# Two-layer decoder on one core: a norm, the loads and the splitting of a linear attention joined with its projections, an int8 conversion moved to ScalarE, and ternary weights handled in halves

## The diff under test

It has three parts. The ternary weights are handled in halves of 2048 columns, and what the averaging pass throws away is written as int8. The norm of the causal attention, the loads, the splitting and the projections become one program without loops: loads are issued at its start (key weights, four context chunks, value and query weights, then the small feature blocks), the key products come first, with norms, splits and transposes between them, then the value products, then the queries. The int8 conversion goes from GpSimd to ScalarE, in pieces of 2048 columns: eight among the tiles of the norm ahead of the last sublayer, four in the steps 4 to 7 of that sublayer.

```diff
 class Ternary:
-    CH, CW = 4, 1024
+    CH, CW = 2, 2048
...
 def project_and_norm(...):
-                if ffw is not None:
-                    for m in range(2):
-                        pool.wait_ge(ffw.w_in[m], 16)
-                        nc.gpsimd.tensor_copy(ffw.W[:, m], ffw.Wi[:, m].bitcast(I8)).then_inc(ffw.cast, 1)
...
+                if ffw is not None:
+                    ffw.convert(act, t)
...
-        project_and_norm(c, "cao", None, 0, None, None, last)
-def split_parts(c, name, items, blocks):
...
-                project_linear(c, C, X, W, KP, Q, Vt)
+                project_linear(c, C, X, W, K, KP, Q, V, Vt, BD, FD)
...
+    TURN_AT, XHIGH_AT, XLOW_AT = 6, 7, 8
+    SPLIT_AT = {0: 3, 1: 4, 2: 5, 3: 6, 4: 7}
+    NORM_AT = {3: 5, 4: 6, 5: 7, 6: 8, 7: 9}
...
+        @block.sync
+        def _(sp):
+            for x in range(NP - 1):
+                sp.dma_start(piece(x)[0], source(x)).then_inc(p_in[x], 16)
+            sp.wait_ge(cleared, 1)
...
         @block.tensor
+            for x in range(KX):
+                feature(x)
+                if 0 <= x - TURN_AT < TT:
+                    turn(x - TURN_AT)
+            for s in range(CT):
+                value(s)
+            for x in range(KX, KX + QX):
+                feature(x)
...
         @block.scalar
+            for t in range(3):
+                root_of(t)
+            for x in range(3):
+                part_high(x)
+            for x in range(KX):
+                feature_high(x)
+                if x in SPLIT_AT:
+                    part_high(SPLIT_AT[x])
+                for t, at in NORM_AT.items():
+                    if at == x:
+                        root_of(t)
+                if 0 <= x - XHIGH_AT < TT:
+                    x_high(x - XHIGH_AT)
...
         @block.vector
+            for t in range(3):
+                measure(t)
+            for t in range(3):
+                finish(t)
+            for x in range(3):
+                part_low(x)
+            for x in range(KX):
+                feature_low(x)
+                if x in SPLIT_AT:
+                    part_low(SPLIT_AT[x])
+                for t, at in NORM_AT.items():
+                    if at == x:
+                        measure(t)
+                        finish(t)
+                if 0 <= x - XLOW_AT < TT:
+                    x_low(x - XLOW_AT)
...
 class FfnWeights:
+    PIECES = 4
+    CW = DT * I // PIECES
...
+    def convert(self, act, x):
+        m, part = x // self.PIECES, slice(x % self.PIECES * self.CW, (x % self.PIECES + 1) * self.CW)
+        act.wait_ge(self.w_in[m], 16)
+        self.nc.scalar.copy(self.W[:, m, part], self.Wi[:, m].bitcast(I8)[:, part]).then_inc(self.cast, 1)
...
 def int8_ffn(c, last):
-            pool.wait_ge(ffw.w_in[2], 16)
-            nc.gpsimd.tensor_copy(W[2], ffw.Wi[:, 2].bitcast(I8)).then_inc(ffw.cast, 1)
...
+                if 4 <= n < 4 + FfnWeights.PIECES:
+                    ffw.convert(act, 2 * FfnWeights.PIECES + n - 4)
...
-        junk = early.enter_context(nc.sbuf_tensor("tw_junk", [P, Ternary.CW], BF16))
+        junk = early.enter_context(nc.sbuf_tensor("tw_junk", [P, Ternary.CW], I8))
```

More of the change, by code:

```diff
@@ L2116, in linear_cross_attention @@
             Vt = V[:].rearrange("p (t h c) -> p t h c", t=CT, h=HP)
-            BDf = K[:, 3 * DT * D:3 * DT * D + 2 * HG * FD].rearrange("p (m n) -> p m n", m=2)
             BD = csb("BD", [P, 2, 2, HG * FD], BF16)
@@ L2156, in linear_cross_attention, with project_linear @@
         project_and_norm(c, "lxo", AT, DT, Wo, c.row("l1x_bo"), last, ffw=ffw)
-def project_linear(c, C, X, W, KP, Q, Vt):
+def project_linear(c, C, X, W, K, KP, Q, V, Vt, BD, FD):
     nc = c.nc
@@ L2163, in project_linear @@
     NK, NQ = T2 // 512, T // 512
-    NS = NK + NQ
-    VT = CT // DT
-    with st:
-        bank = ps("bank", [P, 8, D])
-        made, high, low, v_ok, v_out, ones_ok = (sem(n) for n in ("made", "high", "low", "v_ok", "v_out", "ones"))
-        block = st.enter_context(nc.Block())
[L2170 to L2176, removed]
+    KX, QX = NK * DT, NQ * DT
@@ new lines, in project_linear, with piece, source @@
+    WQ, WK, WV = 0, 1, 2
+    NP = 3 + NK + 1
+    BLOCKS = 2 * HG
+    TURN_AT, XHIGH_AT, XLOW_AT = 6, 7, 8
+    SPLIT_AT = {0: 3, 1: 4, 2: 5, 3: 6, 4: 7}
+    NORM_AT = {3: 5, 4: 6, 5: 7, 6: 8, 7: 9}
+    with st:
+        stats, mv, std = sb("stats", [P, TT, 6]), sb("mv", [P, TT, 2]), sb("std", [P, TT])
+        bank, pt = ps("bank", [P, 6, D]), ps("t", [P, 2, DT, P])
+        aggregated, root, inverted, normed, turned, x_hi, x_lo = (
+            sem(n) for n in ("aggregated", "root", "inverted", "normed", "turned", "x_hi", "x_lo"))
+        measured, cleared, part_hi, part_lo, made, high, low, v_ok, v_out, ones_ok = (
+            sem(n) for n in ("measured", "cleared", "part_hi", "part_lo", "made", "high", "low", "v_ok", "v_out", "ones"))
+        p_in = [sem(f"p_in{n}") for n in range(NP)]
+        block = st.enter_context(nc.Block())
+        stage_k = K[:, 0:DT * D].rearrange("p (k n) -> p k n", k=DT)
+        stage_vq = Q[:].rearrange("p a k t -> p (a k t)").bitcast(F32).rearrange("p (m k n) -> p m k n", m=2, k=DT)
+        stage_c = V[:, 0:DT * T2].rearrange("p (k t) -> p k t", k=DT)
+        stage_b = K[:, DT * T2 - 2 * HG * FD:DT * T2].rearrange("p (m n) -> p m n", m=2)
+        weight = lambda n: c.dram[n].rearrange("(k p) n -> p k n", p=P)
+        csrc = c.dram["ctxT"].rearrange("(k p) t -> p k t", p=P)
+        chunk = lambda n: slice(n * 512, (n + 1) * 512)
+        def piece(x):
+            if x == 0:
+                return stage_k, W[:, WK, 0], W[:, WK, 1]
+            if x <= NK:
+                return stage_c[:, :, chunk(x - 1)], C[:, 0, :, chunk(x - 1)], C[:, 1, :, chunk(x - 1)]
+            if x <= NK + 2:
+                m = (WV, WQ)[x - NK - 1]
+                return stage_vq[:, x - NK - 1], W[:, m, 0], W[:, m, 1]
+            return stage_b, BD[:, 0], BD[:, 1]
+        def source(x):
+            if x == 0:
+                return weight("l1x_wk")
+            if x <= NK:
+                return csrc[:, :, chunk(x - 1)]
+            return weight(("l1x_wv", "l1x_wq")[x - NK - 1])
@@ L2178, in _ @@
         @block.gpsimd
         def _(pool):
+            nc.gpsimd.memset(stage_b, 0.0).then_inc(cleared, 1)
+            pool.wait_ge(part_lo, 1 + NK)
             nc.gpsimd.memset(Vt[:, :, :, 2 * HD:2 * HD + 2], 1.0).then_inc(ones_ok, 1)
+        @block.sync
[3 more added lines that the diff above has]
+            sp.wait_ge(cleared, 1)
+            for m, n in enumerate(("l1x_wqf", "l1x_wkf")):
+                for j in range(HG):
+                    sp.dma_start(stage_b[j * HD:(j + 1) * HD, m, j * FD:(j + 1) * FD], c.dram[n]).then_inc(p_in[NP - 1], 16)
@@ L2182, in _, with dst, bias, feature @@
+        def dst(part, x):
+            if x < KX:
+                return KP[:, part, x % DT, chunk(x // DT)]
+            return Q[:, part, (x - KX) % DT, chunk((x - KX) // DT)]
+        def bias(x):
+            return c.col("l1x_bk" if x < KX else "l1x_bq", x % DT)
         @block.tensor
         def _(pe):
[L2184 to L2193, removed]
+            def feature(x):
+                if x >= 4:
+                    pe.wait_ge(low, x - 3)
+                if x < KX:
+                    pe.wait_ge(part_lo, 2 + x // DT)
+                else:
+                    pe.wait_ge(part_lo, NP - 1)
+                    pe.wait_ge(x_lo, TT)
+                src, m, n = (C, WK, x // DT) if x < KX else (X, WQ, (x - KX) // DT)
+                g = x % DT
+                part_product(nc, bank[:, x % 4, :], lambda p, k: W[:, m, p, k, g * P:(g + 1) * P],
+                             lambda q, k: src[:, q, k, chunk(n)], DT).then_inc(made, 1)
+            def value(s):
+                pe.wait_ge(part_lo, 2 + NK)
+                if s >= 2:
+                    pe.wait_ge(v_out, s - 1)
+                part_product(nc, bank[:, 4 + s % 2, :], lambda p, k: C[:, p, k, s * P:(s + 1) * P],
+                             lambda q, k: W[:, WV, q, k, :], DT).then_inc(v_ok, 1)
+            def turn(t):
+                pe.wait_ge(normed, t + 1)
+                if t >= 2:
+                    pe.wait_ge(x_lo, t - 1)
+                for f in range(DT):
+                    mm = nc.tensor.transpose(pt[:, t % 2, f, :], c.X[:, t, f * P:(f + 1) * P], c.ident[:])
+                mm.then_inc(turned, 1)
+            for x in range(KX):
[6 more added lines that the diff above has]
+                feature(x)
@@ L2195, in _, with root_of, part_high @@
         @block.scalar
         def _(act):
[L2197 to L2200, removed]
+            def root_of(t):
+                act.wait_ge(aggregated, t + 1)
+                nc.scalar.activation(std[:, t:t + 1], mv[:, t, 1:2], ACT.Sqrt, bias=c.eps[:, 0:1]).then_inc(root, 1)
+            def part_high(x):
+                src, hi, lo = piece(x)
+                act.wait_ge(p_in[x], 16 * (BLOCKS if x == NP - 1 else 1))
```

(56 more changed lines are left out.)

## What the kernel has to compute

```python
x = _layernorm(x + _L0_attn_ref(x, ...))            # linear attention with decay
x = _layernorm(x + _L0_xattn_ref(x, ctx, ...))      # attention on int8 codes
x = _layernorm(x + _L0_ffn_ref(x, ...))             # 8 experts, ternary weights: sign-like rounding by mean |w|
x = _layernorm(x + _L1_attn_ref(x, ...))            # causal attention
x = _layernorm(x + _L1_xattn_ref(x, ctx, ctx, ...)) # linear attention, below
x = _layernorm(x + _L1_ffn_ref(x, ...))             # feed-forward with int8 weights

def _L1_xattn_ref(query, key, value, attention_mask, Wq, bq, Wk, bk, Wv, bv, Wqf, Wkf, Wo, bo):
    q = heads(query, Wq, bq, Sq); k = heads(key, Wk, bk, Sk); v = heads(value, Wv, bv, Sk)
    q_prime = relu(q @ Wqf.T); k_prime = relu(k @ Wkf.T) * attention_mask[:, None, :, None]
    kv = einsum('bhnf,bhne->bhfe', k_prime, v)
    qkv = einsum('bhmf,bhfe->bhme', q_prime, kv)
    ...
```

## Baseline

| | |
|---|---|
| median of three runs | 2269.61 us |
| profiled execution | 2268.59 us, span 2266.8 us |
| TensorE busy | 1729.4 us (76%) |
| VectorE busy | 1403.3 us (62%) |
| ScalarE busy | 1130.3 us (50%) |
| GpSimd busy | 281.2 us (12%) |
| absolute values of the ternary weights, ScalarE | 96 x 1056 ns |
| signs of the ternary weights, ScalarE | 96 x 1138 ns |

### One profiled run, no edit

One profiled execution on the slowest core, in us unless ns is written; L12 is line 12 of the kernel. 1 busy time (PEld: TensorE's weight loads), 2 busy tenths in 40 slices (PEclk: granted clock), 3 DMA queues, 4 the chain that ended last, 5 costly groups with the idle time before them and its releaser, 6 DMA issues. The chain is left out here.

```text
span 2266.8 us, 27930 instructions
## 1 busy us (share of the span) xinstructions
PE 1729.4 (76%) x9206; PEld 873.5 (39%) x9206; DVE 1403.3 (62%) x2740; ACT 1130.3 (50%) x2003; POOL 281.2 (12%) x227
## 2 busy tenths in 40 slices
PE   8976687456666666746755589999997299986998
PEld 4543233223333333332322244545553144762444
DVE  2666488767777777554534577878875523227545
ACT  1786488357777777314533367666763411111311
POOL 1120033300000000120102331222201100004000
PEclk9988798755555555668978699999998699797999
DMA  7477678568898888464764366565642300010001
GB/s 302 160 252 253 215 263 272 129 127 164 162 158 165 159 164 152 123 254 99 187 145 112 99 143 132 101 138 105 142 87 55 131 0 0 1 69 6 1 1 38
DMA packets 541154, 298.25 MB, mean 132 GB/s; under 512 B 465888, under 2 KB 491360, under 8 KB 535776
## 3 DMA queue, kind: packets, MB, share of 16 engines
q1 hardware_dynamic: 535520, 277.65, 50.0%
q0 software_dynamic: 5504, 18.94, 2.8%
HBM read 136.72 MB, written 45.90 MB: 81 GB/s over the span
## 5 line engine op out<-in xcount | busy, mean ns | idle before, releaser
L1156 DVE TENSOR_REDUCE sm_half<-sm_M 128x1 f32<-128x1536 f32 x128 | 224.8, 1757 | 84.7 <-PE sm_M L1113 84.5
L1113 PE MATMUL sm_M<-room 96*128 96x512 bf16 x384 | 184.1, 617 | 120.6 <-ACT sm_count L1182 91.5
L1182 ACT ACTIVATE sm_count<-sm_M,sm_bias,sm_qs 128x1536 int16<-128x1536 f32 x128 | 207.6, 1622 | 0.0
L1182 ACT ACTIVATE sm_count<-sm_F,sm_bias,sm_qs 128x512 int16<-128x512 f32 x128 | 99.5, 777 | 132.7 <-DVE sm_bias L1168 131.2
L1774 PE MATMUL ca_bank<-ca_WH,ca_XH 128*128 128x512 bf16 x384 | 147.4, 384 | 12.2 <-DVE ca_G L1943 12.2
L1131 PEld LDWEIGHTS sm_O<-room,sm_codeT 128*128 128x128 f16 x2048 | 106.7, 112 | 111.3 <-issue 101.8
L1774 PE MATMUL ca_bank<-ca_WL,ca_XH 128*128 128x512 bf16 x384 | 147.4, 384 | 0.0
L1774 PE MATMUL ca_bank<-ca_WH,ca_XL 128*128 128x512 bf16 x384 | 146.9, 383 | 0.0
L1895 ACT ACTIVATE ca_e<-ca_bank,ca_bia,ca_rq 128x128 f32<-128x128 f32 (+3 forms) x128 | 78.7, 615 | 118.4 <-DVE ca_bia L1957 117.8
L1121 PE MATMUL sm_F<-room 96*128 96x512 bf16 x128 | 76.6, 598 | 60.2 <-ACT sm_count L1182 60.2
L2383 PE MATMUL ff_bank<-fw_X,fw_W 128*128 128x512 f16 x512 | 113.4, 385 | 0.0
(11 more groups left out here) (387 smaller groups left out, 3712.0 us busy)
## 6 DMA issues: line engine op xcount, KB each, us to landing
ternary<-room SPq DMA_DIRECT2D x24, 1024.0 KB, 5.0
room<-in_l0f_g SPq DMA_DIRECT2D x8, 2048.0 KB, 10.4
room<-in_l0f_u SPq DMA_DIRECT2D x8, 2048.0 KB, 9.8
room<-in_l0f_d SPq DMA_DIRECT2D x8, 2048.0 KB, 10.8
fx_TW<-ternary SPq DMA_DIRECT2D x4, 3072.0 KB, 10.4
fx_TW<-ternary POOLq DMA_DIRECT2D x24, 512.0 KB, 4.5
room<-key_parts SPq DMA_DIRECT2D x48, 128.0 KB, 3.0
slot_out<-ex_out SPq DMA_DIRECT2D x23, 256.0 KB, 2.3
```

The source lines that it names most:

```text
L1113: mm = nc.tensor.matmul(pM[:, u % 2, q * 512:(q + 1) * 512], QS[:, u * P:(u + 1) * P], keys(u, FEW + q * 512), start=True, stop=True)
L1156: nc.vector.tensor_reduce(half[:, u, 0:1], pM[:, u % 2, :], AX.X, ALU.max).then_inc(m_max, 1)
L1182: nc.scalar.activation(count[:, u % 3, part], src, ACT.Exp, bias=bias[:, u:u + 1], scale=qs[:, u:u + 1], accum_out=esum[:, n, u:u + 1]).th ...
```

## Measured

Faster: a run takes 1.1% less time than it did.

The changed kernel takes 2242.97 us (median of four runs, 2238.60 to 2252.26) against 2268.09 us before; the ratio is 0.989 with a 95% interval of 0.9865 to 0.9915. The change makes the kernel faster by 25 us where 45 were forecast. The profiled execution took 2252.26 us, the slowest of the four, with a span of 2250.5 us.

A forecast was written before the change was run, and what follows sets the result against it. Nothing was taken to bound the kernel as a whole; each stage has its own limit. The terms summed as 2269.6 - 20 - 17 - 8 = 2224.6 us; predicted 2224 us, between 2208 and 2239.

The forecast's parts named there:

- the head start: Before the linear attention's projections: loads issued at about 1768 us, not 1785.15, let TensorE start some 32 us earlier.
- The first term: Stretch before the linear attention's projections: loads need not wait for the norm; 32 us earlier less 12 us, net 20 us.
- the 12 us given back: Among the key products: transposes (some 6 us) stand between them and VectorE has splits and norms among its remainders; 12 us off.
- its way to a slower kernel: Splits and norms hold each of 16 key products back 3 us (48 us), other gains off the path: 2286 us; chance 0.02.
- 17 us were forecast: Norm after the linear attention and feed-forward start: conversions on ScalarE remove both stalls; 10 + 7 = 17 us net.
- 8 us were forecast: Ternary weights: 96 passes become 48, saving some 30 us of ScalarE; transfers and VectorE close behind, so 8 us counted.

## Looking back

### Why the prediction was wrong: the head start was real, and an order of steps gave all of it back

The forecast was 2224 us, 45 us below the kernel before, as the sum of three terms. The kernel took 2242.97 us, 25 us below. Two terms hold, one of them shown in its own stretch more surely than in the whole time, and one is missing.

**The main cause: transposes that wait for the step they stand in.** The first term was 20 us from joining the norm, the loads, the splits and the projections of the linear attention: 32 us of head start for TensorE, less 12 us for transposes and VectorE's extra work among the key products. The head start came as forecast (the first product 13.3 us behind the norm's first statistic, 45.7 us before). The step that failed is the 12 us given back: it was 33 us, since the way from that statistic to the first product of the attention's core, the program behind the projections, took 153.8 us against 153.1. With the three old programs put back and the rest of the change kept, the kernel took 2242.03 us (154.2 us on that way), the same as the changed one, so the joining as written is worth nothing.

The reason can be read off the constants in the diff. One step is one key product on each of the three engines. TensorE transposes normed tile t behind key product t+6, into one of two buffers, and so needs tile t-2 to be done with. VectorE makes the remainder of tile t-2 in step (t-2)+8, which is t+6 again, and behind the remainder of that step's own key product. So TensorE finishes a product and then stands until ScalarE has copied it, VectorE has made its remainder and then that of the tile: six waits of 2.25 to 4.6 us, 17.8 us in all (in the two longest, a tile's norm on VectorE stands on that way as well). The products behind five of the waits were slow as well: 4.0 to 5.0 us in place of 2.75, some 8.5 us more together, with a granted clock of 0.77 over the stretch in which the waits fall (45 us), between the two levels of 1.2 and 2.4 GHz. Moving one constant, so that the tile's remainder is made one step sooner with no work added or removed, took the kernel to 2220.90 us, 22 us below; the waits fell to 2.3 us, every key product behind them showed 2.75 us at the granted clock of 1.00, and the way from the norm to the core took 128.6 us. So the 12 us are enough for an order in which no transpose waits for its own step: by the profiles such a joining is worth 24.5 us, with 8 given back. What had looked like VectorE's load was the order of the steps. The page "Perfetto Trace Analysis" of the Trainium skill (Optimization Strategy) says that a gap which repeats on the engine that should be busy can mean too few buffers. Here the gap repeated behind a two-deep buffer, and the same two buffers did once the release came a step earlier; a third buffer was not tried.

The prediction did see this direction: its way to a slower kernel had each of 16 products held back by 3 us. Such waits came true behind six products. It put them down to the splits and norms, gave the slower outcome a chance of 0.02, and did not ask which step each wait looks at.

**The conversion on ScalarE: right in its stretch.** 17 us were forecast for the norm ahead of the last sublayer and that sublayer's start, because GpSimd's casts held VectorE's operations (15.26 us for a tile's scaling, 7.01 us for a 128x16 product). In the profiles that window went from 64.7 to 45.6 us, and the two operations to 0.6 us and 176 ns. Four profiles with the casts on ScalarE show 45.6 to 46.1 us there, two with the casts on GpSimd 64.7 and 60.5 us. The whole time says less: with the conversion alone put back on GpSimd the median rose by 9.4 us, over four runs that spread over 23 us, while the ratio to the kernel before stayed at 0.989. So the stall is shown, and what its removal gives the kernel is known only as somewhere up to the 19 us of the window. The page "SBUF — State Buffer" of the Trainium skill (Who interferes with whom) states that VectorE and GpSimd share one pair of ports, which some of VectorE's operations need, that whichever issues first has it for a whole instruction, and that ScalarE never waits there. The trace agrees for the 128x16 product: it started 0.03 us behind the third cast and ended with it, after 7.01 us. For the scaling of 15.26 us the order does not fit: the profile shows it starting 1.0 us ahead of the casts that it ended with, though times on GpSimd are rough there.

**The halves of the ternary weights: right.** 8 us were forecast; with quarters put back alone the time rose by 9.5 us, and the profile of the changed kernel reached the norm 9.6 us sooner than the one of before. ScalarE's passes shrank as forecast (96 of 1056 ns became 48 of 1910 ns) and part of the saving turned into waits for transfers: ScalarE's waits for the stores rose from 7.0 to 11.3 us.

**What does not come from the joining.** The core of the linear attention, with the same instructions in every kernel, took 106.6 us in the profile of before and 118.9 us in that of after, at granted clocks of 0.84 and 0.74; the forecast had no term for it. The core has two batches of 128 float32 products, and a batch took 25 to 26 us at the granted clock of 0.50 or 14.5 us at 1.00. Before, the first batch ran slow and the second fast; in the changed kernel both ran slow, and the second batch (26.2 us in place of 14.5) is 11.7 of the 12.3 us. Both ran slow with the three old programs put back too (117.2 us), and only one with the ternary quarters put back (111.5 us) or with the casts put back on GpSimd (111.6 us). So the joining is not needed for it. Whether the halves and ScalarE's casts together bring it about or chance does cannot be told from one profile of each kernel, and single profiles differ by 12 us from it alone. Why a batch gets the lower clock was not tried.

### What to carry to other kernels

When steps of several engines are interleaved by constants, write down for each wait the step of the waiter and the step of the work it waits for; where both are the same, the engines take turns, however little each has to do. A head start is worth what is left of it at the end of the stretch, so compare the stretch from end to end, and take a load on the engine that is waited for as the cause only when its busy time says so. Moving a conversion from GpSimd to ScalarE can pay where VectorE stands on the path beside it; judge it by the stretch when whole times spread by more than the gain.

### What the runs showed of the hardware that was not expected

The two batches of float32 products of keys and values in the core of the linear attention (128 products each, the same instructions) ran at either level of the clock, both levels within one execution. The lines are the two batches and 10 us out of each in the kernel before, then the two batches and 10 us out of the second in the changed kernel:

```profile
1934.50 25.79 PE L2258 MATMUL lc_bank<-lx_V,lc_kf 128*128 x128 [1.58 <-DVE lc_kf L2301]
1995.02 14.50 PE L2258 MATMUL lc_bank<-lx_V,lc_kf 128*128 x128 [1.58 <-DVE lc_kf L2301]
...
1940.00:1950.00 10.00, 10.00 (x49) 10.00 (x49) 0.00 (x0) 0.00 (x0) 0.00 (x0) 0.50 0.01 2
2000.00:2010.00 10.00, 10.00 (x89) 9.65 (x89) 0.00 (x0) 0.42 (x3) 0.00 (x0) 1.00 0.00 0
```

```profile
1927.15 25.15 PE L2340 MATMUL lc_bank<-lx_V,lc_kf 128*128 x128 [1.58 <-DVE lc_kf L2383]
1986.33 26.21 PE L2340 MATMUL lc_bank<-lx_V,lc_kf 128*128 x128 [1.58 <-DVE lc_kf L2383]
...
2000.00:2010.00 10.00, 10.00 (x49) 10.00 (x48) 0.00 (x0) 0.00 (x0) 0.00 (x0) 0.50 0.00 0
```

TensorE was busy throughout these windows, as this view counts it, and the wait ahead of every batch is the same 1.58 us; yet three of the four batches ran at the level of 1.2 GHz (a granted clock of 0.50). A busy TensorE did not keep the higher level here. And two GpSimd casts in a row can hold one VectorE operation over both (15.26 us beside 13.95 us of casts) or let others in between them (4.88 and 5.52 us beside 14.36 us), with the same instructions on GpSimd.
